# Two node stages of a graph network: a later block for two engines, and a multiply moved from ScalarE to GpSimd

**Profiler page.** The page is one execution under the profiler, slowest core; times in us unless marked ns, Lnnn a source line. Parts: engine busy times, 40 slices in busy tenths (PEclk is TensorE's granted clock), DMA queues, the critical chain, the costliest instruction groups (busy, mean ns, idle before and its releaser), DMA issues. The chain is left out here.

```text
span 4847.9 us, 56704 instructions
## 1 busy us (share of the span) xinstructions
PE 3112.7 (64%) x11125; PEld 1882.7 (39%) x11125; DVE 3038.1 (63%) x8069; ACT 2536.5 (52%) x7729; POOL 2765.1 (57%) x2918
## 2 busy tenths in 40 slices
PE   4699999999999782554555555555355555555551
PEld 3344444444444371433333433333233333333331
DVE  7788788888888653545555555566354555545557
ACT  3588888888888641333333333343233333333347
POOL 2366556666666305666666666623666666666652
PEclk8899999999999995776777677778576667767776
DMA  5332233333233244444444444424444444444435
GB/s 165 95 87 85 82 86 87 88 87 86 85 88 87 75 127 130 117 129 116 128 128 119 128 116 129 128 59 126 116 119 128 116 129 128 119 128 122 123 108 161
DMA packets 274567, 540.54 MB, mean 111 GB/s; under 512 B 73156, under 2 KB 161983, under 8 KB 274240
## 3 DMA queue, kind: packets, MB, share of 16 engines
q0 software_dynamic: 134912, 376.36, 28.9%
q1 hardware_dynamic: 132308, 154.29, 10.1%
q10 hardware_dynamic: 7020, 6.40, 0.4%
HBM read 495.47 MB, written 41.31 MB: 111 GB/s over the span
## 5 line engine op out<-in xcount | busy, mean ns | idle before, releaser
L1247 POOL DMA_INDIRECT arena<-h_rows,idx x1856 | 1766.1, 952 | 1119.9 <-issue 514.9
L1382 PE MATMUL ps<-arena,z 128*128 128x264 f32 x3712 | 1352.6, 518 | 323.5 <-DVE arena L1494 164.6
L769 POOL DMA_INDIRECT arena<-y_rows,idx x928 | 899.3, 969 | 706.3 <-ACT arena L800 304.2
L1502 DVE TENSOR_TENSOR z<-ps,z 128x264 f32 x928 | 396.3, 427 | 1154.0 <-remote 602.1
L1306 ACT ACTIVATE z<-z 128x256 f32<-128x256 f32 x928 | 377.7, 407 | 1415.6 <-PE ps L1382 756.8
L1382 PEld LDWEIGHTS ps<-arena,z 128*128 128x128 f32 x3712 | 880.3, 256 | 548.7 <-DVE arena L1494 196.8
L798 ACT ACTIVATE arena<-arena 128x128 f32<-128x128 f32 x2784 | 906.0, 390 | 177.8 <-DVE arena L885 148.4
L840 PE MATMUL ps<-arena 128*128 128x512 f32 x1856 | 899.3, 608 | 24.8 <-DVE z L893 20.8
L1298 ACT ACTIVATE z<-iota,dst_x 128x128 f32<-128x128 f32 x1856 | 641.5, 393 | 26.3
L1494 DVE TENSOR_TENSOR arena<-arena,ps 128x520 f32<-128x520 f32 x928 | 630.4, 685 | 0.0
L832 PE MATMUL ps<-arena 128*128 128x512 f32 x928 | 489.4, 610 | 93.7 <-DVE arena L885 86.5
(11 more groups left out here) (231 smaller groups left out, 2999.9 us busy)
## 6 DMA issues: line engine op xcount, KB each, us to landing
z<-lo_rows SPq DMA_DIRECT2D x116, 512.0 KB
arena<-h_rows,idx POOLq DMA_INDIRECT x1856
arena<-y_rows,idx POOLq DMA_INDIRECT x928
z<-seg_rows SPq DMA_DIRECT2D x232, 64.0 KB
h_rows<-arena SPq DMA_DIRECT2D x98, 132.0 KB, 1.8
arena<-h_rows SPq DMA_DIRECT2D x98, 132.0 KB, 2.9
arena<-res_rows SPq DMA_DIRECT2D x98, 128.0 KB, 2.8
z<-in_ea_rows SPq DMA_DIRECT2D x464, 8.0 KB
```

Of the source, the lines that this page charges most:

```text
L769: pool.indirect_dma_start(out=ring[:, r, :], out_offset=None, in_=s.y_rows, in_offset=bass.IndirectOffsetOnAxis(ap=rows_of[:, u, n:n + 1], ...
L1247: pool.indirect_dma_start(out=ring[:, u * SCORED + n, :], out_offset=None, in_=h_rows, in_offset=bass.IndirectOffsetOnAxis(ap=s.idx[:, u, ...
L1382: last = t.matmul(ps[:, bank[q % 4], 0:ROW], sel[:, q % SELS, k, :], ring[:, u * SCORED + 2 * q + k, :], start=(k == 0), stop=(k == 1))
L1502: v.tensor_tensor(dst, ps[:, bank[q % 4], 0:ROW], dst, ALU.add).then_inc(z_ok, 1)
```

**Old kernel.**

| what | us |
|---|---|
| time, median of 3 runs | 4850.11 (4839.32 to 4850.82) |
| profiled execution: its time | 4849.69 |
| profiled execution: span of the trace | 4847.9 |
| `gat_between`: first to last start of DVE's evacuation (49 blocks) | 3258.4 to 3362.1 |
| `gat_out`: first to last issue of a store of the output (49 blocks) | 4769.4 to 4840.6 |
| in `gat_out`, the denominators are ready at | 4761.4 |

**Computes.**

```python
h = (x @ W).reshape(n, HEADS, HID)             # HEADS = 4, HID = 64
...
alpha = ex / denom[dst]                        # softmax over the edges of a node
msg = h[src] * alpha[:, :, None]
out = segment_sum(msg, dst) + b
...
h = gat_conv(x, W1, ...);  h = elu(h)
h = gat_conv(h, W2, ...);  h = elu(h)
return x + h
```

**Modification.** In `gat_between`, all of ScalarE's bodies and DVE's evacuation stand one block later. In `gat_out`, the multiply by the reciprocals is one operation of GpSimd in place of four of ScalarE, and DVE's and ScalarE's bodies stand at later blocks. A body that does nothing gets a name, `later`.

```diff
+def later(k, u):
+    return None
 ...
 def gat_between(nc, s, a):
-            run_stages(sp, BLOCKS, B, [load] + [lambda k, u: None] * 11 + [store])
+            run_stages(sp, BLOCKS, B, [load] + [later] * 11 + [store])
 ...
-            run_stages(act, BLOCKS, B, [negative, exp, lambda k, u: None, copy_t, lambda k, u: None, evacuate])
+            run_stages(act, BLOCKS, B, [later, negative, exp, later, copy_t, later, evacuate])
 ...
-            run_stages(dve, BLOCKS, B, [divide, join, lambda k, u: None, elu, lambda k, u: None, lambda k, u: None, evacuate])
+            run_stages(dve, BLOCKS, B, [divide, join, later, elu, later, later, later, evacuate])
 ...
 def gat_out(nc, s, a, out):
-            run_stages(pool, BLOCKS, B, [own])
+            def divide(k, u):
+                if not peeled(k, B):
+                    pool.wait_ge(q["elu_ok"], k - B + 1)
+                sums = s.sums[:, bass.ds(k * ROW, SUMS)]
+                pool.tensor_tensor(by_head(x[:, u, :]), feats(sums), wide(rec, k), ALU.mult).then_inc(q["x_mul"], 1)
+
+            run_stages(pool, BLOCKS, B, [own, divide])
 ...
-            act.wait_ge(q["shared"], 3)
-
-            def divide(k, u):
-                if not peeled(k, B):
-                    act.wait_ge(q["elu_ok"], k - B + 1)
-                sums = by_head(s.sums[:, bass.ds(k * ROW, SUMS)])
-                for h in range(HEADS):
-                    last = nc.scalar.activation(x[:, u, h * HID:(h + 1) * HID], sums[:, h, 0:HID], ACT.Copy,
-                                                scale=rec[:, bass.ds(k, 1), h:h + 1].rearrange("p o h -> p (o h)"))
-                last.then_inc(q["x_mul"], 1)
 ...
-            run_stages(act, BLOCKS, B, [divide, lambda k, u: None, negative, exp, lambda k, u: None, lambda k, u: None, store])
+            run_stages(act, BLOCKS, B, [later, later, negative, exp, later, later, store])
 ...
-            run_stages(dve, BLOCKS, B, [join, lambda k, u: None, elu, add])
+            run_stages(dve, BLOCKS, B, [later, join, later, later, elu, add])
```

**Effect.** New time over old: 0.9963, so close to no change.

The changed kernel takes 4837.16 us (median of 14 runs, 4824.5 to 4847.2), the kernel before beside it 4855.68 us (14 runs): a ratio of 0.9963 with a 95% interval of 0.9954 to 0.9972, or 18.5 us less. The profiled execution took 4833.1 us, its span is 4831.3 us.

The account below looks back on a forecast made before the run. Waits between ScalarE and DVE bound the stretch between the layers, ScalarE the output, then DVE and GpSimd in turns. With -14 us between the layers and +18 at the output, +4 gave 4854 us; range 4838 to 4872 us.

Parts of the forecast that it names:

- The loop of waits between the layers: Between the layers: ScalarE's turn starts at DVE's join, DVE's evacuation ending that turn waits for it; evacuations 2.28 us apart.
- The loop opened by moving both, ScalarE's list and the evacuation, one block later: Between the layers: with both one block later, DVE waits for a turn already finished, leaving only its own pace.
- DVE's new pace between the layers, taken as 1.9 us a block over 43 blocks with 2 us given back: Between the layers: 1.77 us, taken as 1.9, saves 16 us over 43 blocks; a longer pipeline returns 2: -14 us.
- The output, limited by DVE and GpSimd in turns: Output stage: ScalarE's 1.56 us a block gives way to DVE and GpSimd alternating, 1.84 us a block.
- Its size, +18 us from 1.93 in place of 1.56 us over 49 blocks: Output stage: 1.84 us plus register work and waits makes 1.93, 0.37 us more for 49 blocks; start and tail about unchanged.
- The outcome on the faster side: Both stages: good interleaving, 1.77 and 1.75 us a block, gives -20 and +9 us, 4839 us; chance of faster 0.13.

**Why the prediction was wrong.**

It forecast 4854 us, +4, from -14 between the layers and +18 at the output. Measured were 4837.16 us and -18.5, from -31 and +12. The main cause is the part between the layers: with only DVE's evacuation there moved one block later, that stretch took 84.5 us in place of 116.1, and the kernel 29 us less (ratio 0.994). Both parts had the forecast sign, and both sizes were off on the same side.

**The loop of waits between the layers: held.** Before, ScalarE's turn began with the negative of a block that DVE had joined in this same turn, and DVE's evacuation at the end of the turn waited for the end of ScalarE's. The turn was the sum of both: 2.28 us. The whole change took 31.1 us off that stretch.

**The loop opened by moving both, ScalarE's list and the evacuation, one block later: wrong in its first half.** Moving every body of an engine's list by one leaves the order of its instructions as it was, and engines meet only at semaphores. ScalarE's list moved alone left the stretch at 116.2 us. DVE's evacuation moved alone did all.

**DVE's new pace between the layers, taken as 1.9 us a block over 43 blocks with 2 us given back: this step failed.** This is the term that put the time outside the range. From the first to the last of its 49 evacuations DVE took 103.7 us before and 72.5 us after. The last five turns, in which it has fewer operations, took 4.5 and 4.6 us. The 43 turns ahead of them took 99.2 and 67.9 us, which is 2.31 and 1.58 us each. So the 43 blocks were counted rightly, and 0.73 us went per block, not 0.38.

Three things were mis-sized in the new pace. First, the prediction's own sum, four operations of DVE at 0.34 us and 0.41 us for one of GpSimd, gave 1.77 us, and 0.13 us was added on top for imperfect interleaving; the trace has 1.75 to 1.78 us as the commonest turn, and 1.33 to 1.34 us as a turn that GpSimd does not touch. Second, not every turn has an operation of GpSimd in it: GpSimd runs ahead of DVE, and in the changed kernel 13 of its 49 operations had started within the first 10 us, before the first evacuation, which left 36 for the 43 turns. Third, an operation of GpSimd cost less than 0.41 us. DVE's own operations fill 56.9 of the 67.9 us (41 turns of four at 1.34 us, and two turns of three, 1.00 and 0.96 us), which leaves 0.31 us for each of the 36. Of these, 21 started beside the evacuation, which reads PSUM and one SBUF input, and kept their undisturbed 0.61 to 0.62 us; DVE's next operation then took 0.57 to 0.85 us in place of 0.41, depending on how far the evacuation had got. Another 7 ran when the evacuation was next, and it took 0.41 us all the same.

Nothing was given back either: from the last divide to the last evacuation it is 8.3 us before and 7.6 us after, from the first divide to the first evacuation 12.0 and 12.2 us.

A count over the whole stretch, made after the result, comes closer: 196 operations of DVE at 0.34 us and 49 of GpSimd at 0.41 us make 86.7 us; measured 85.0 us. It charges GpSimd's operations too much and leaves out DVE's waits at the end (2.0 us).

**The output, limited by DVE and GpSimd in turns: held.** In that stage only DVE's bodies stand at later blocks, ScalarE's remaining ones kept their places. With the output stage alone changed, that stage took 91.6 us where the kernel before has 79.0; with DVE's list alone changed and the multiply left on ScalarE it took 78.5 us. So the loss belongs to the multiply on GpSimd. With GpSimd's own-share multiply cut to 4 columns the changed stage fell from 91.3 to 71.2 us, with no wait taken away.

The Trainium skill has this in "SBUF — State Buffer", section "Who interferes with whom": a DVE instruction with two SBUF inputs contends with a GpSimd instruction that reads SBUF, and one with at most one SBUF input, outside the modes that use both ports, does not. The traces agree with both halves. DVE's operations on two SBUF tiles took up to 0.83 to 0.87 us beside GpSimd's where they take 0.41 alone; the evacuation, with one input in PSUM and one in SBUF, took at most 427 ns in all 49 blocks of the kernel before and at most 426 ns in the changed one, also where an operation of GpSimd was running when it started.

**Its size, +18 us from 1.93 in place of 1.56 us over 49 blocks: mis-sized.** The pace before was right: DVE's joins run from 4762.6 to 4837.6 us, 75.0 / 48 = 1.56 us. After, they run from 4734.8 to 4820.8 us, 86.0 / 48 = 1.79 us and not 1.93. Of the 0.14 us, 0.09 is a margin for register work and waits that was added to a sum of 1.84 us; DVE's three groups of operations show 3.5 us of idle time in the whole stage, all of it ahead of the first four joins. The rest is that not every block had two operations of GpSimd among three of DVE's: the first four spacings of the joins, with fewer of DVE's operations between them, are 1.26 to 1.49 us, and the last three, with GpSimd done, 1.00 to 1.01 us. So the pace gave +11.0 us, and the start (1.5 us from the denominators to the first join before, 2.3 after) and the tail (2.5 and 3.0 us from the last join to the last add) gave 1.3 us more, where the prediction had them unchanged. That gives 91.3 - 79.0 = +12.3 us. Counted by operations, 147 of DVE at 0.34 us and 98 of GpSimd at 0.41 us make 90.2 us.

**The outcome on the faster side** was named in the prediction as its strongest rival, 4839 us by good interleaving in both stages (1.77 and 1.75 us a block), with -20 and +9 us. Its side was right, its reason only in part: the margins were indeed not there, but the larger share between the layers came from turns without an operation of GpSimd and from operations that cost 0.31 us. The measured median of 4837.16 us lies just below the range, which began at 4838 us, and the likeliest value was 17 us off. The change itself was forecast worse than that, +4 for -18.5 us: the kernel before has a median of 4855.68 us beside the changed one and had 4850.11 us when the forecast was made, and that this brought the two totals closer is luck. What was off pushed mostly towards slower: the margins on top of both sums, an operation of GpSimd charged in full to every turn, and the 2 us given back. Only the start and tail of the output went the other way.

**What to carry to other kernels.**

In a loop of turns over several engines, look for an engine that waits at the end of its turn for another engine that it released in the same turn; the turn is then the sum of both, and one place more of distance on the waiting body alone parts them (here 2.31 us became 1.58). Distances between bodies of one list count: moving ScalarE's whole list did nothing here (116.2 us against 116.1). Before moving an elementwise operation to GpSimd, count what DVE does beside it with two SBUF inputs: here up to 0.41 us of DVE's time went for each of GpSimd's, and taking four operations a block off ScalarE, which set the pace, made the stage longer because of it. Where both engines are full, count operations times spacing for the whole stage, ask how many turns really have the other engine's operation in them, and add no margin that the rows don't show.

**What the runs showed of the hardware.**

The waiting of DVE for GpSimd stands in no idle time: it is inside DVE's duration, and the page shows DVE busier (88.5 us of a 92 us window at the output) and not waiting. The quantized spacings give it away: 1.01, 1.42, 1.84 and 2.26 us per block, steps of 0.41 us per operation of GpSimd among three of DVE.

Which operation DVE ran when GpSimd's began mattered. In the changed kernel, 36 of GpSimd's operations began between the first and the last evacuation: 21 beside an evacuation, with its PSUM input, and all took their undisturbed 0.61 to 0.62 us; 15 beside an operation with two SBUF inputs and took 0.61 to 0.91 us. Where DVE's next operation had two SBUF inputs it took up to 0.85 us; where it was the evacuation, 0.41. It is not a strict rule of who waits: with only the evacuation moved, 3 of 21 that began beside it (0.29 to 0.31 us after its start) took 0.91 to 0.92 us, and there DVE's next operation took 0.41. And a GpSimd operation of 128x4 elements, 0.20 to 0.54 us long by the trace, hardly delayed DVE between the layers: most turns took 1.33 to 1.36 us.

That an output stage with the multiply back on ScalarE and the changed stretch between the layers is the better kernel is seen in the run with that stretch alone changed: 4803.86 us against 4834.53 us (ratio 0.9916, where the whole change has 0.9963). DVE's evacuation moved alone gives the same, 4805.28 us.
